# Two attention and feed-forward layers on eight cores: SyncE issues the transfers of the maximum rows

## The edit

The wait for the copy to `max_rows` and the issue of the DMA into the stack move from ScalarE's `max_t` job to SyncE's. The data, the destination and the semaphores stay.

```diff
@@ SyncE's walk of the jobs
                 elif kind == "stack":
                     stack_in(u)
+                elif kind == "max_t":
+                    half, g = divmod(u, 4)
+                    item, _, _, h = half_of(half)
+                    sp.wait_ge(act_read, ACTQ[job] + 1)
+                    sp.dma_start(q_stack[item % 2][MAX_TERM::2 * TERMS, 2 * g:2 * g + 2, HT * h:HT * h + HT],
+                                 max_rows[:, u % 2, :]).then_inc(rows_loaded[u % 2], 16)
@@ ScalarE's walk of the jobs
                     nc.scalar.copy(max_rows[:, u % 2, :], bank[0:MAX_ROWS, :]).then_inc(act_read, 1)
-
-                    half, g = divmod(u, 4)
-                    item, _, _, h = half_of(half)
-                    act.wait_ge(act_read, ACTQ[job] + 1)
-                    act.dma_start(q_stack[item % 2][MAX_TERM::2 * TERMS, 2 * g:2 * g + 2, HT * h:HT * h + HT],
-                                  max_rows[:, u % 2, :]).then_inc(rows_loaded[u % 2], 16)
```

## The program it belongs to

```python
def attention(x, qkv_w, qkv_b, out_w, out_b):       # 16 heads of 8, x is (16, 512, 128)
    q, k, v = split(x @ qkv_w + qkv_b, 3)           # to heads
    q, k = apply_rotary(q), apply_rotary(k)
    weights = softmax(q @ k.T * 8 ** -0.5)          # 512 x 512 for each head
    return (weights @ v) @ out_w + out_b            # heads merged

def ffn(x, gamma, beta, w1, b1, w2, b2):            # w1, w2 dequantized
    h = layernorm(x) * gamma + beta
    return x + 0.5 * (silu(h @ w1 + b1) @ w2 + b2)  # 128 -> 512 -> 128

x = x + attention(layernorm(x), a_weights)
x = x + ffn(layernorm(x), ffn_weights)
x = x + attention(layernorm(x), b_weights)
x = x + ffn(layernorm(x), ffn_weights)              # the same feed-forward weights
```

## Baseline

| of the profiled execution | |
|---|---|
| span, slowest of 8 cores | 325.1 us |
| TensorE busy | 274.6 us, 84% |
| VectorE busy | 233.8 us, 72% |
| ScalarE busy, without the issuing of DMAs | 194.7 us, 60% |
| DMA issues of ScalarE | 32, median 605 ns each |
| ScalarE's DMA queue, q10 | 768 packets, 0.26 MB |
| SyncE's DMA queue, q1 | 21744 packets, 19.02 MB |
| share of the chain that ended last | TensorE 47%, VectorE 20%, ScalarE 14%, DMA 9% |
| of it the DMA of `max_rows` into `qk_stack` | 8% |

### Its profile

The page is one execution under the profiler, slowest core; times in us unless marked ns, Lnnn a source line. Parts: engine busy times, 40 slices in busy tenths (PEclk is TensorE's granted clock), DMA queues, the critical chain, the costliest instruction groups (busy, mean ns, idle before and its releaser), DMA issues.

```text
span 325.1 us, 6654 instructions; the slowest of 8 cores (313.9 to 325.1 us)
## 1 busy us (share of the span) xinstructions
PE 274.6 (84%) x2308; PEld 123.5 (38%) x2308; DVE 233.8 (72%) x507; ACT 194.7 (60%) x419; POOL 129.8 (40%) x265
## 2 busy tenths in 40 slices
PE   5576798898869998899987979989798998979674
PEld 1331332433324444433442425334244344333453
DVE  4595879898858779797249878889777997841211
ACT  2211016787748767878960276777587778779321
POOL 5363225364222339436802574361224235061050
PEclk9595557999979999999997589999899999999756
DMA  6865600006630000000653000045500000000000
GB/s 157 128 184 163 193 3 1 4 2 230 164 99 1 4 4 0 3 4 1 229 155 110 1 1 3 3 156 172 163 3 17 4 3 4 17 5 1 2 16 16
DMA packets 22545, 19.70 MB, mean 61 GB/s; under 512 B 2160, under 2 KB 20336, under 8 KB 22512
## 3 DMA queue, kind: packets, MB, share of 16 engines
q1 hardware_dynamic: 21744, 19.02, 20.7%
q10 hardware_dynamic: 768, 0.26, 0.4%
HBM read 10.88 MB, written 8.13 MB: 58 GB/s over the span
## 4 chain that ended last, share of the span: by engine, by line
PE 47%; DVE 20%; ACT 14%; DMA 9%; issue 7%; POOL 1%; ACTq 1%; DVEq 0%; POOLq 0%
PE o_bank L529 10%; DVE neg_max L752 10%; ACT probs L650 10%; DMA qk_stack<-max_rows 8%; PE vec_bank L501 7%; PE act_bank L512 7%; PE vec_bank L634 6%; PE act_bank L626 5%; PE act_bank L594 3%; PE act_bank L485 3%; PE vec_bank L576 2%; DVE xn L836 2%; DVE act_sb L814 2%; ACT fc_y L719 1%; PE vec_bank L602 1%
## 5 line engine op out<-in xcount | busy, mean ns | idle before, releaser
L752 DVE TENSOR_REDUCE neg_max<-vec_bank 128x1 f32<-128x512 f32 x256 | 161.2, 683 | 25.8 <-PE vec_bank L501 23.8
L650 ACT ACTIVATE probs<-act_bank 128x512 f32<-128x512 f32 x256 | 137.6, 603 | 48.2 <-PE act_bank L512 43.4
L529 PE MATMUL o_bank<-probs,v_sb 128*32 128x256 f32 x1024 | 84.3, 397 | 5.1 <-ACT probs L650 4.5
L501 PE MATMUL vec_bank<-qk_stack 64*128 64x512 bf16 x256 | 67.0, 418 | 7.3 <-DVE neg_max L752 4.9
L512 PE MATMUL act_bank<-qk_stack 64*128 64x256 bf16 x512 | 51.9, 281 | 11.3 <-DMA qk_stack<-max_rows 8.2
L918 POOL CAST max_parts<-neg_max 128x8 bf16<-128x8 f32 x32 | 7.7, 241 | 100.4 <-DVE neg_max L752 100.3
L512 PEld LDWEIGHTS act_bank<-qk_stack 64*128 64x128 bf16 x512 | 15.2, 95 | 56.7 <-ACT probs L650 21.0
L529 PEld LDWEIGHTS o_bank<-probs,v_sb 128*32 128x32 f32 x1024 | 21.3, 108 | 31.9 <-ACT probs L650 13.9
L501 PEld LDWEIGHTS vec_bank<-qk_stack 64*128 64x128 bf16 x256 | 19.0, 97 | 30.2 <-DVE neg_max L752 18.7
L634 PE MATMUL vec_bank<-w,act_sb 128*128 128x128 f32 x128 | 19.3, 314 | 6.2 <-DVE act_sb L814 6.2
L814 DVE SCALAR_TENSOR_TENSOR act_sb<-fc_t,fc_y 128x512 f32<-128x512 f32 x16 | 11.0, 686 | 18.3 <-ACT fc_t L723 18.3
(11 more groups left out here) (81 smaller groups left out, 308.8 us busy)
## 6 DMA issues: line engine op xcount, KB each, us to landing
qk_stack<-qk_dram SPq DMA_DIRECT2D x7, 512.0 KB, 6.2
qk_dram<-parts SPq DMA_DIRECT2D x8, 384.0 KB, 3.3
qk_dram<-parts SPq DMA_DIRECT2D x4, 768.0 KB, 3.7
qk_stack<-qk_dram SPq DMA_DIRECT2D x11, 256.0 KB, 4.3
qk_dram<-parts SPq DMA_DIRECT2D x8, 128.0 KB, 4.2
qk_stack<-qk_dram SPq DMA_DIRECT2D x7, 128.0 KB, 4.1
x_all<-in_x SPq DMA_DIRECT2D x2, 256.0 KB, 4.7
w_sb<-in_w_attn SPq DMA_DIRECT2D x2, 256.0 KB, 5.4
```

The source lines that it names most:

```text
L501: nc.tensor.matmul(vec_slot(("max", m, s))[:, :], q_stack[item % 2][rows, 2 * g + a, qt * P:(qt + 1) * P], k_stack[item % 2][rows, 2 * g + ...
L529: mm = nc.tensor.matmul(o_bank[32 * j:32 * j + 32, 0:HT], v_sb[item % 2][:, kc, 4 * g + j, :], probs[:, e % PBUF, s, a, :], start=kc == 0, ...
L650: nc.scalar.activation(probs[:, u % PBUF, s].rearrange("p a n -> p (a n)"), act_bank[n % ACT_RING][:, :], ACT.Exp, scale=SCALE).then_inc(a ...
L752: nc.vector.tensor_reduce(neg_max[:, n % 2, qt, s:s + 1, a], vec_bank[place % VEC_RING][:, :], AX_X, ALU.max, negate=True).then_inc(vec_re ...
```

## Measured

New time over old: 1.0513, so slower.

The changed kernel took 342.47 us, the median of four runs (339.43 to 348.69), against 326.99 us (325.09 to 328.51) for the kernel before on the same chip. The ratio is 1.0513, 95% interval 1.0437 to 1.0589: slower by 5%, or 15.5 us. Some executions on all eight cores fall into a slower state, one of these four among them; the medians here include such runs and the ratios leave them out, so a ratio is not the quotient of the medians beside it. The profiled execution's span is 342.4 us, against 325.1 us before, on core 5 in both.

What follows compares the result with a forecast made beforehand. The prediction took SyncE's program order as decisive, with in-order TensorE 84% busy and waiting for rows. It summed 326.7 + 8 (first load) + 6 (last load) + 2 (clock) - 3 (ScalarE's freed issues) to about 340 us, range 331 to 350 us.

Steps and rivals of the forecast that it cites:

- the main term: Rows of groups 5 and 21 wait in SyncE's list behind stack loads, landing near 93 instead of 82.7, 233 instead of 224 us.
- The first load: Stack load near 80 us: row 10 us later, about 3 us back from group 6, 1 to 2 us more for group 4.
- the last one: Last stack load: row ready at 221.01 us lands near 233 instead of 224 us, 3 us come back, about 6 us.
- In the same queue behind 2 MB: Group 5's row, issued at about 86.2 us, stands in SyncE's queue behind loads running until about 92 us, landing near 93.
- The gain of 3 us: On ScalarE: 32 issues of 0.60 us leave, 19 us of its time, counted as 3 us because the chain seldom waits for it.
- The 1 to 2 us for group 4: At the load near 80 us: group 4's row now waits for the first parts, adding 1 to 2 us.
- The clock term: On TensorE: stalls of 10 us may cost some clock, 1 to 2 us.

## Review

### Why the prediction was nearly right, and which of its terms were not

**The direction and the main term held.** The forecast was 340 us, from a SyncE that works its list in order and comes to the rows of groups 5 and 21 only behind a stack load, with rows landing about 10 and 9 us later than before. The measured time is 342.5 us against 327.0 us, ratio 1.051, and the stalls of TensorE are 9.8 and 10.3 us. The main cause is the place of two transfers of 8 KB in SyncE's list, the maximum rows of groups 5 and 21 of the 32: with only those two moved to SyncE the kernel took 342.35 us; with only those two left on ScalarE and the other 30 moved it took 327.15 us; with all 32 on SyncE but those two ahead of the stack load it took 325.90 us.

**Three places come right behind a stack load, and the forecast priced two.** It passed over group 16 without a reason, and took the load ahead of group 21 for the next one behind that of group 5, where it is the next but one. That this cost nothing in the sum has a cause that the trace shows: in the changed kernel the rows of group 16 were copied at 191.40 us, 16 us after the last load of that item was issued. What stalls is a place behind the loads together with a row that is ready before them.

**The first load was sized right part by part, the last one was 2 us short.** For the load at 80 us the forecast had 10 us later, 3 us given back by the next group, and 1 to 2 us for group 4, 8 us in all. TensorE's wait for group 5 grew from 0.52 to 9.82 us, that for group 6, 2.77 us before, went away, and that for group 4 grew from 0.41 to 2.07 us; its waits for rows from 70 to 100 us grew from 3.7 to 11.9 us, by 8.2 us. For the last load the forecast had 9 us less 3 us, 6 us; the waits from 212 to 245 us grew from 3.5 to 11.5 us, by 8.0 us. There the stall was 10.3 us and group 22 gave back only its 2.1 us.

**Where the 13.3 us of the first stalled row went.** From its copy to its landing, 1.8 us were spent waiting for the parts to land, 4.5 us issuing seven loads, and 7.0 us landing beside 2 MB. With the row put behind the wait but ahead of the loads it was held for 3.3 us, landed in 1.7 us, and the kernel lost only 0.8% (interval 0.1% to 1.5%). It is the loads in front, not the wait, that cost most.

**"In the same queue behind 2 MB" was the right size with a mixed reason.** The forecast had the row at 93 us in the old trace's time because it stands behind the loads in one queue. When ScalarE issued those rows in its own queue, held until the first load had landed, they took 5.5 us to land on average over the eight cores (5.4 and 3.8 us on the slowest), against 6.4 us from SyncE (7.0 and 6.4 us on the slowest). So most of the landing time would be there in another queue too: it comes from being issued while the loads are in flight. That kernel took 337.5 us, ratio 1.026 (1.009 to 1.042), about half of the loss; its rows were also held for a shorter time, 4.5 instead of 5.9 us on average, so the half that went is not the price of the queue alone, and how it divides stays open. The Trainium skill, "DMA: Bandwidth & Descriptors", section "Issuing engines are not separate DMA queues", says that DMAs started by different engines run on the same 16 DMA engines and interleave. The traces agree: 5.4 us in the separate queue with the loads in flight compare with 1.7 us for such a row ahead of the loads.

**The gain of 3 us was mis-sized: it measured as nothing.** The forecast credited 32 issues of 0.60 us that leave ScalarE with 3 us. With 30 of them gone and groups 5 and 21 left on ScalarE, the ratio to the kernel before was 1.006 (0.999 to 1.013), and with all 32 gone and those two ahead of the loads 1.000 (0.993 to 1.006). TensorE was busy for 85% of those spans, and ScalarE waited for scores instead, 46.1 and 48.0 us where it had been 43.4 us. Left out of the sum, that term alone moves the forecast from 340 to 343 us. The intervals reach to 0.7% on the fast side, so a gain of up to 2 us is not excluded.

**The 1 to 2 us for group 4 show in the waits and not in the time.** In SyncE's list this group comes behind the transfers of the next item's first parts. SyncE issued the row of group 4 at 72.66 us, 2.4 us after its copy, and TensorE waited 2.07 us for it, where it had waited 0.41 us: 1.7 us, as forecast. But moving only groups 5 and 21, with group 4 back on ScalarE, cost as much (ratio 1.0508) as moving all 32 (1.0513). The intervals, 0.7 to 1.2% to either side, are too wide to exclude 1 us.

**The clock term: the loss behind a stall has the right size, its net cost is not shown.** After each stall TensorE restarted slow. Windows of the changed kernel (us, then PE, PEld, DVE, ACT and POOL busy, granted clock, DMA share, GB/s):
```profile
91.00:97.00 6.00, 5.99 (x42) 2.55 (x43) 3.03 (x7) 3.05 (x7) 0.74 (x4) 0.55 0.00 1
...
240.00:246.00 6.00, 5.83 (x37) 2.52 (x38) 2.92 (x6) 3.05 (x7) 0.58 (x3) 0.50 0.00 0
```
The matching windows of the kernel before, behind its shorter stalls of 2.8 and 2.1 us:
```profile
92.00:98.00 6.00, 5.99 (x54) 2.23 (x54) 4.10 (x8) 4.07 (x9) 1.47 (x5) 0.72 0.01 2
...
232.00:238.00 6.00, 5.96 (x54) 2.19 (x54) 4.08 (x8) 4.04 (x9) 1.47 (x5) 0.72 0.01 3
```
A granted clock of 0.50 is the lower level, 1.2 GHz; TensorE was full in both pairs of windows but got 37 to 42 matmuls through instead of 54.

In the changed kernel, from the landing of the late rows to the next group's copy it took 4.3 us (90.97 to 95.28 us), where it had been 3.0 us (82.69 to 85.68 us, of the same groups before), 1.3 us more; behind the second stall it took 4.3 us as well (240.12 to 244.44 us). If that one lost as much, it is 2.6 us for both, an estimate, where 1 to 2 us had been put down. With only groups 5 and 21 on SyncE the same stretch took 4.3 us behind each stall too. But there the clock came back sooner behind the first stall, one of 13.0 us:
```profile
90.50:93.50 3.00, 2.97 (x20) 1.06 (x22) 1.29 (x2) 1.60 (x4) 0.00 (x0) 0.50 0.00 0
93.50:97.00 3.50, 3.50 (x40) 1.70 (x35) 2.70 (x10) 2.29 (x6) 0.79 (x4) 0.87 0.04 7
```
TensorE was busy for 274.5 us in all in that kernel, no longer than the 274.6 us before, and it took the same 342.35 us; the kernel before has slow stretches of its own. So the clock's net share of the loss lies between nothing and 2.6 us and stays open. The Trainium skill, "TensorE: Matmul & The Clock Gate", section "Part 1: The HAM clock gate", ties the clock to how busy the engine has been of late; 0.50 right behind 10 us of idleness agrees with it.

### What to carry to other kernels

Before a DMA issue is moved to an engine that seems idle, list what that engine's program has directly in front of it, and what each of those jobs waits for: a small transfer that something needs at once inherits their waits, their issue times and the bytes they have put in flight. Then look at when the transfer is ready: of the three places behind a load here, only the two whose rows were ready first cost anything. If it must go there, place it ahead of the bulk loads; the places of two jobs made the difference between 342.5 us and 325.9 us here. The issue time taken from ScalarE, 60% busy, brought nothing that could be measured here, with TensorE at 84 to 85% and ScalarE waiting for its scores.

### What was not expected of the hardware

A second queue was less of a way round the loads than it looked. An 8 KB transfer issued while 2 MB were in flight took 5.9 us in ScalarE's queue in the kernel before and 5.4 us when the late row was issued by ScalarE, nearly as long as the 6.4 to 7.0 us behind the loads in SyncE's own queue; 3.8 us was the best. Over all eight cores the averages were 5.5 us for the late rows from ScalarE and 6.4 us from SyncE. Ahead of the loads such a transfer took 1.7 us.

The issue itself is no cheaper on SyncE: the median is 588 ns there and 605 ns on ScalarE for the same transfer. The records of the two engines in the changed and the old kernel (duration ns min/median/max):
```profile
L467 SPq DMA_DIRECT2D qk_stack<-max_rows x32: 587/588/2887, 42.0 to 309.1; - x32
```
```profile
L661 ACTq DMA_DIRECT2D qk_stack<-max_rows x32: 595/605/1054, 45.2 to 292.4; - x32
```
Right behind seven loads it is dearer: with only those two rows moved to SyncE, the timeline of SyncE has
```profile
82.65 0.51 SPq L425 DMA_DIRECT2D qk_stack<-qk_dram  x1
83.19 3.54 SPq L467 DMA_DIRECT2D qk_stack<-max_rows  x1
...
235.45 2.40 SPq L467 DMA_DIRECT2D qk_stack<-max_rows  x1
```
The issues of these two took 3.5 and 2.4 us, six and four times the median.
